# Filling the query and key stacks of a transformer block by 18 copies inside SBUF in place of a way through DRAM

**Profiler page.** The page is one execution under the profiler, slowest core; times in us unless marked ns, Lnnn a source line. Parts: engine busy times, 40 slices in busy tenths (PEclk is TensorE's granted clock), DMA queues, the critical chain, the costliest instruction groups (busy, mean ns, idle before and its releaser), DMA issues.

```text
span 98.5 us, 1779 instructions; the slowest of 8 cores (95.5 to 98.5 us)
## 1 busy us (share of the span) xinstructions
PE 86.5 (88%) x573; PEld 47.2 (48%) x573; DVE 63.4 (64%) x245; ACT 40.5 (41%) x90; POOL 35.4 (36%) x66
## 2 busy tenths in 40 slices
PE   5914599899999988679999999999999999999970
PEld 2203334733225752333455444445448694697760
DVE  5637725793542399999999984000836858978860
ACT  6600207600010252072978884896843432224300
POOL 6939300401071295017478889335220032000000
PEclk9996559995555589999999999999999999999999
DMA  2899902842671673000000000000000000000201
GB/s 52 117 267 282 336 6 78 266 85 47 176 226 32 191 201 93 3 1 2 4 8 5 0 5 1 7 3 3 0 7 0 0 0 0 0 0 0 60 0 53
DMA packets 3711, 6.45 MB, mean 65 GB/s; under 512 B 563, under 2 KB 2611, under 8 KB 3699
## 3 DMA queue, kind: packets, MB, share of 16 engines
q1 hardware_dynamic: 3702, 6.33, 23.7%
HBM read 4.97 MB, written 1.31 MB: 64 GB/s over the span
## 4 chain that ended last, share of the span: by engine, by line
PE 67%; DVE 18%; DMA 6%; ACT 3%; issue 2%; SPq 1%; DVEq 0%
PE s_bank L848 14%; PE pv_bank L889 10%; DVE s_bank L660 10%; PE s_bank L866 10%; PE s_bank L953 8%; DMA early_sb<-early 6%; PE s_bank L780 4%; PE s_bank L990 3%; PE s_bank L812 3%; DVE silu_rep L600 3%; PE pv_bank L786 2%; PE pv_bank L925 2%; DVE row_max L660 2%; PE pv_bank L816 2%; PE misc L902 2%
## 5 line engine op out<-in xcount | busy, mean ns | idle before, releaser
L660 DVE CUSTOM_DVE_ANT_0 s_bank<-s_bank,causal_row 128x128 f32<-128x128 f32 (+3 forms) x64 | 29.1, 528 | 8.5 <-PE s_bank L848 8.5
L515 ACT ACTIVATE probs<-s_bank 128x512 f32<-128x512 f32 x40 | 22.1, 594 | 7.0 <-PE s_bank L866 6.5
L848 PE MATMUL s_bank<-k_stack,q_stack 125*128 125x512 bf16 (+3 forms) x52 | 13.4, 328 | 2.1 <-DVE row_max L660 1.9
L866 PE MATMUL s_bank<-q_stack,k_stack 128*128 128x256 bf16 (+1 forms) x96 | 14.9, 260 | 0.3 <-ACT probs L515 0.3
L889 PE MATMUL pv_bank<-probs,v_aug 128*32 128x256 f32 (+1 forms) x192 | 12.8, 353 | 0.0
L452 POOL TENSOR_SCALAR_AFFINE_SELECT probs<-probs 128x512 f32<-128x512 f32 x15 | 9.4, 634 | 6.2 <-ACT probs L515 6.2
L866 PEld LDWEIGHTS s_bank<-q_stack,k_stack 128*128 128x128 bf16 x96 | 7.1, 99 | 7.6 <-issue 6.1
L953 PE MATMUL s_bank<-h2T,ffn_sb 128*128 128x256 f32 x40 | 10.1, 386 | 0.0
L660 DVE DVE_READ_ACCUMULATOR2_ANT row_max<- 128x1 f32 x64 | 9.1, 143 | 0.0
L848 PE MATMUL s_bank<-k,q 32*128 32x128 f32 (+2 forms) x24 | 8.8, 539 | 0.4 <-ACT q L487 0.3
L511 ACT ACTIVATE max_rows<-misc 24x128 bf16<-24x128 bf16 x8 | 2.1, 262 | 15.8 <-PE misc L897 15.8
(11 more groups left out here) (127 smaller groups left out, 120.5 us busy)
## 6 DMA issues: line engine op xcount, KB each, us to landing
k_stack<-k_scr SPq DMA_DIRECT2D x4, 288.0 KB
q_stack<-q_scr SPq DMA_DIRECT2D x4, 288.0 KB
ffn_sb<-ffn SPq DMA_DIRECT2D x1, 960.0 KB, 10.0
late_sb<-late SPq DMA_DIRECT2D x1, 645.0 KB, 8.1
k_scr<-k_parts SPq DMA_DIRECT2D x2, 256.0 KB, 3.1
q_scr<-q_parts SPq DMA_DIRECT2D x3, 128.0 KB, 2.7
early_sb<-early SPq DMA_DIRECT2D x1, 322.5 KB, 6.0
qkv_sb<-qkv SPq DMA_DIRECT2D x1, 320.0 KB, 6.5
```

What stands on the lines that cost most here:

```text
L515: nc.scalar.activation(probs[:, 512 * n:512 * (n + 1)], s2_bank[n % S2_BANKS][:, :], ACT.Exp, scale=SCALE).then_inc(exp_done, 1)
L660: inst = nc.vector.tensor_tensor_reduce(out=src, in0=src, in1=causal_row[:, T - w:T], scale=1.0, scalar=MASKED, op0=ALU.add, op1=ALU.max, ...
L848: inst = nc.tensor.matmul(dst[:, at:at + w], q, k, start=True, stop=True)
L866: inst = nc.tensor.matmul(dst[:, at:at + P * nq], k_stack[:, hh, P * kt:P * (kt + 1)], q_stack[:, hh, P * qt:P * (qt + nq)], start=not mas ...
```

**Old kernel.**

| what | us |
|---|---|
| time, median of 3 runs (lowest, highest) | 99.74 (99.69, 100.12) |
| profiled execution, span of the slowest core | 98.5 |
| spans of the eight cores | 95.5 to 98.5 |
| TensorE (PE) busy | 86.5 (88%) |
| VectorE (DVE) busy | 63.4 (64%) |
| ScalarE (ACT) busy | 40.5 (41%) |
| GpSimd (POOL) busy | 35.4 (36%) |

**Task.**

```python
h = _layernorm(x, axis=-1) * (1 + ca) + sa          # x: (8, 512, 128), one row of 8 per core
q = split_heads(h @ Wq + bq)                        # (8, 16, 512, 8)
k = split_heads(h @ Wk + bk)
att = jnp.einsum('bhtd,bhsd->bhts', q, k) * (1.0 / math.sqrt(Dh))
att = jnp.where(causal[None, None], att, -jnp.inf)
att = jax.nn.softmax(att, axis=-1)
```

**Change tried.** The two DRAM scratch tensors go. Each of the six parts (three of keys, three of queries) is copied from its SBUF tile [128, 512] into eight neighbouring partitions of its stack, three times over, by three transfers as soon as the part is ready; 18 transfers on SyncE in all. One semaphore counts all of them, and each stacked score waits for the full count where it waited for the two transfers of its own group. The small transfers of the maxima come after the 18 in SyncE's order.

```diff
-        scr_written = {a: sem(f"scr_written_{a}") for a in "kq"}
-        stacked = [sem(f"stacked{g}") for g in range(G)]
+        stacked = sem("stacked")
...
+        def stack_rows(a, part, other):
+
+            tile, parts = {"k": (k_stack, k_parts), "q": (q_stack, q_parts)}[a]
+            at = DH * (PARTS * part + other if a == "q" else PARTS * other + part)
+            return tile[at:at + DH, :, :], parts[:, part, :]
...
-                    if a == "q":
-                        sp.dma_start(q_scr[s], parts[:, s, :]).then_inc(scr_written[a], 16)
-                    elif s < PARTS - 1:
-                        sp.dma_start(k_scr[s:s + PARTS + 1:PARTS].rearrange("s p t -> p s t"),
-                                     parts[:, s, :].unsqueeze(1).to_broadcast([P, 2, T])).then_inc(scr_written[a], 16)
-                    else:
-                        sp.dma_start(k_scr[s], parts[:, s, :]).then_inc(scr_written[a], 16)
-            def stack(g):
-
-                for a, stack, scr, slot in (("k", k_stack, k_scr, P * T), ("q", q_stack, q_scr, 0)):
-                    sp.wait_ge(scr_written[a], 16 * PARTS)
-                    rows = bass.AP(scr.tensor, GH * g * T, [[H * T, PARTS * DH], [slot, PARTS], [1, GH * T]])
-                    sp.dma_start(stack[0:KROWS, GH * g:GH * (g + 1), :], rows).then_inc(stacked[g], 16)
+            def stack_part(a, part):
+
+                if part < PARTS - 1:
+                    sp.wait_ge(part_ready[a], part + 1)
+                else:
+                    sp.wait_ge(low_ready[a], 1)
+                for other in range(PARTS):
+                    rows, src = stack_rows(a, part, other)
+                    sp.dma_start(rows, src).then_inc(stacked, 16)
+
+            sp.wait_ge(zeros_ready, 1 + G)
+            for part in range(PARTS):
+                for a in "kq":
+                    stack_part(a, part)
...
-            for g in range(PAIR):
-                stack(g)
-            maxima(0, 0)
-            for g in range(PAIR, G):
-                stack(g)
-            for g in range(1, G):
-                maxima(g, 0)
-            for g in range(G):
-                maxima(g, 1)
+            for half in range(HALVES):
+                for g in range(G):
+                    maxima(g, half)
...
-                    pe.wait_ge(stacked[g], 32)
+                    pe.wait_ge(stacked, 16 * HALVES * PARTS * PARTS)
```

More of the change, by code:

```diff
@@ L37 @@
 MAX_AT = P - PARTS
-K_SLOTS = 2 * PARTS - 1
 HALVES = 2
@@ L141, in block_kernel @@
 def block_kernel(nc, x, early, qkv, late, ffn, minus_one, out):
-    q_scr = nc.dram_tensor("q_scr", [PARTS, P, T], BF16, kind="Internal").ap()
-    k_scr = nc.dram_tensor("k_scr", [K_SLOTS, P, T], BF16, kind="Internal").ap()
     with ExitStack() as ctx:
@@ L306, in _ @@
             sp.dma_start(k_stack[MAX_AT:P, :, :].rearrange("p h t -> p (h t)").bitcast(F32), minus_one).then_inc(minus_in, 16)
[L308 to L311, removed]
-                    else:
-                        sp.wait_ge(low_ready[a], 1)
-                    if a == "q":
-                        sp.dma_start(q_scr[s], parts[:, s, :]).then_inc(scr_written[a], 16)
-                    elif s < PARTS - 1:
-                        sp.dma_start(k_scr[s:s + PARTS + 1:PARTS].rearrange("s p t -> p s t"),
-                                     parts[:, s, :].unsqueeze(1).to_broadcast([P, 2, T])).then_inc(scr_written[a], 16)
-                    else:
-                        sp.dma_start(k_scr[s], parts[:, s, :]).then_inc(scr_written[a], 16)
-            def stack(g):
-                for a, stack, scr, slot in (("k", k_stack, k_scr, P * T), ("q", q_stack, q_scr, 0)):
-                    sp.wait_ge(scr_written[a], 16 * PARTS)
-                    rows = bass.AP(scr.tensor, GH * g * T, [[H * T, PARTS * DH], [slot, PARTS], [1, GH * T]])
-                    sp.dma_start(stack[0:KROWS, GH * g:GH * (g + 1), :], rows).then_inc(stacked[g], 16)
+            def stack_part(a, part):
[10 more added lines that the diff above has]
+                    stack_part(a, part)
             def maxima(g, half):
```

**Estimate beforehand.** The prediction took TensorE at half clock, not a transfer, as the bound before; copies from about 17 us take 17.2 us, plus 1.3 us to be told: 35.5 us, 2.3 us late on 99.7 us, forecast 102.2 us, range 99.6 to 114.

**Effect.** The kernel now needs 24.5% more time.

| | time, us (lowest to highest) | runs | ratio, 95% interval |
|---|---|---|---|
| before | 99.93 (99.69 to 100.42) | 4 | |
| after | 124.45 (123.98 to 124.97) | 4 | 1.2448 [1.2382, 1.2515] |

The change makes the kernel slower by a quarter. The span of the slowest core went from 98.5 to 122.3 us. The two profiles are of different cores, but all eight cores grew alike: 95.5 to 98.5 us before, 119.4 to 122.3 us after.

A forecast was written before the change was run, and what follows sets the result against it.

The forecast's parts named there:

- no transfer set the end before: Where the change acts, the chain runs through TensorE at half clock to the first stacked score at 33.25 us without a wait.
- only the last copy's landing counts: Every stacked score waits for all 18 copies, so what counts is whether the last lands by 33.25 us.
- a delay there is paid in full: At the first stacked score: 2.3 us late costs all of it, as VectorE's reductions follow without slack.
- the rate of the copies: Eight destination partitions get eight engines at 17 GB/s each, 137 GB/s, so the 2.36 MB of copies take 17.2 us.
- the last landing was told: After the copies' 34.2 us, about 1.3 us more to be told, giving 35.5 us.
- the rival: Eight neighbouring partitions take in only 61 GB/s: copies take 39 us, land near 57 us, kernel 123 us; chance 20%.
- an estimate of 44 us and about 127 us: From the skill page: ports of about 27 GB/s, eight neighbours reach two; copies take 44 us, kernel about 127 us.
- The issues: On SyncE's queue, 0.40 us per copy, 7.2 us for 18; from 15.76 us the last leaves at about 23 us.

**Why the prediction was wrong.**

**The main cause.** Each copy writes into eight neighbouring partitions, and these take in only about 60 GB/s together. The 2.36 MB of the 18 copies then need 39 us where the schedule leaves some 17 (from 16.5 us to the first stacked score at 33.25 us), the last lands at about 56 us, and TensorE waits 23.95 us in one piece. The measured loss is 24.5 us (124.45 against 99.93). With the same copies sent into every ninth partition, and nothing else changed, the rate was about 170 GB/s and the kernel took 100.24 us against 100.15 us before.

**What held.** The prediction said that no transfer set the end before, so that an earlier stack buys nothing: with the copies into every ninth partition they ended at 32.3 us and the time did not move (ratio 1.0013). It said that only the last copy's landing counts, against the 33.25 us at which TensorE gets to the first stacked score, and that a delay there is paid in full. The runs bear this out: with the score 3.8 us late (copies into every third partition) the kernel was 4.5 us longer, and with it 23.3 us late 24.5 us longer. From that score to the end it took 65.3 us before and 65.7 us after.

**The step that failed** was the rate of the copies: "eight destination partitions get eight engines: 8 x 17 = 137 GB/s, so 2.36 MB takes 17.2 us". The count of engines was about right (a DMA share of 0.57, about nine of 16). But what an engine moves was taken from writes to DRAM and from reads into 72 partitions, and carried over to copies whose engines all write into two groups of four neighbouring partitions. There each engine moved some 7 GB/s and not 17, and the term was 39 us and not 17.2 us. With the receiving partitions out of each other's way an engine moved 19 GB/s, about 170 GB/s in all, and 2.36 MB took some 14 us: even without the crowding the term was wrong, and the kernel was unchanged and not 2.3 us slower. Two small terms did not matter: the last landing was told 0.8 us after the last packet of the copies and not 1.3 us (55.72 and 56.57 us in the kernel after), and 99.7 us plus 2.3 us are 102.0 us and not 102.2.

**The price given to the rival.** The prediction named the true mechanism as a rival, that eight neighbouring partitions take in only 61 GB/s and the kernel takes 123 us, with a chance of 20%, and its range ended at 114 us. The chance was too small and the range left it out. That the 61 GB/s came out was luck. It was read from a quarter of a microsecond (12.50 to 12.75 us of the kernel before) as the end of a 48 KB load into three partitions, and the packets of the trace say otherwise: the bytes of that stretch are two packets of 7,680 bytes, rows of the 960 KB weight load, and the three packets of the 48 KB load, 16,384 bytes each, had all started by 12.23 us (bytes are counted where a packet starts). The Trainium skill, page "SBUF — State Buffer", section "Door 1: The DMA port swizzle", has each port take about 27 GB/s, with partitions 32 apart on the same port. Its figures had stood beside the rival as an estimate of 44 us and about 127 us (about 128 with the 1.3 us that the other sums add for the last landing). The runs agree with it roughly, and where they differ the measurement decides: 30 GB/s for each of two ports in the changed kernel, 27.5 GB/s for each of four when 16 of the 18 copies went into partitions eight apart, two partitions 32 apart to a port.

**The issues** were mis-sized as well, without effect. The prediction took 0.40 us for one, from writes to DRAM whose issues cost 0.32 to 0.44 us. The copies cost 0.61 to 0.77 us while the queue had room, and with the copies into every ninth partition all 18 were out at 28.2 us and not at 23 us, still in time for the scores at 33.25 us.

**What to carry to other kernels.**

Price a transfer into few partitions by the ways into SBUF that its partitions reach, as well as by engines and bytes; a rate read from transfers over 72 or 128 partitions says nothing about one over eight. Where the order of rows is free, as in a contraction, spread the rows of each transfer (here every ninth partition instead of eight neighbours, worth 24 us), and keep partitions 32 apart out of the same transfer, as far as one run shows it. And before a detour through DRAM is removed, look whether anything waits for it: here nothing did, and with the copies spread its removal was worth nothing (100.24 us against 100.15 us).

**What the runs showed of the hardware.**

- Eight receiving partitions in one copy, by their spacing: neighbours about 60 GB/s, every eighth about 110, every third about 125, every ninth about 170. The order is not that of the distance. It is that of how many of the eight partitions share a way, if a way serves four neighbours and the four that are 32 partitions on: four on each of two ways, two on each of four, at most two on any of six, one on each of eight. A packet of 1 KB took (median on the slowest core) 158, 85, 66 and 46 ns in these four.
- Queued copies did not make up for one another. The three copies of one key part go to partitions 24 apart and so to different groups of four, and yet the 18 together moved 60 GB/s.
- When the copies back up, so does the queue that issues them. SyncE's timeline of the kernel after (start us, us for all in the entry, then engine, line, operation and tiles) has three issues in about 2 us at first and in 7.19 us later:

```profile
15.17 2.11 SPq L317 DMA_DIRECT2D k_stack<-k_parts  x3
...
25.18 7.19 SPq L317 DMA_DIRECT2D k_stack<-k_parts  x3
32.41 6.28 SPq L317 DMA_DIRECT2D q_stack<-q_parts  x3
```

  An issue then lasts about as long as a copy at 60 GB/s takes (2.2 us), and whatever stands behind it in SyncE's order waits too.
- TensorE, idle from about 33 us, had a granted clock of 0.50 (the 1.2 GHz level) until the scores had run for some 5 us, and 1.00 (the 2.4 GHz level) from 64 us; the wait did not start this, as the clock was 0.50 already from 24 us, with TensorE busy. Two stretches of the kernel after:

```profile
60.00:62.00 2.00, 2.00 (x8) 0.40 (x5) 1.82 (x7) 0.60 (x1) 1.49 (x4) 0.50 0.03 8
62.00:64.00 2.00, 2.00 (x26) 0.87 (x25) 2.00 (x11) 0.27 (x1) 0.00 (x0) 0.94 0.00 0
```

  It cost little beyond what the kernel before paid, whose clock was 0.50 until 34 us and 1.00 from 36 us: 65.7 against 65.3 us from the first stacked score to the end.
